# A group-normalised convolution on eight cores: first filter half from a second queue, norm product later, more idle products

## The chip, the cores and the metric

The kernel runs on all 8 cores of one Trainium2 chip, one image of the batch of eight to each core. The metric is the device time in microseconds of the slowest core. Times inside an execution are microseconds from the start of a core's span. PE is TensorE, PEld its weight load, DVE VectorE, ACT ScalarE, POOL GpSimd, SP SyncE.

## What is computed

```python
# x: (8, 256, 80, 80), W0: (256, 256, 3, 3), lora_A: (8, 2304), lora_B: (256, 8)
A_kern = lora_A.reshape(8, 256, 3, 3)
def conv_lora(x):                      # 3x3, padding 1
    low = conv(x, A_kern)
    return conv(x, W0) + 2.0 * einsum('or,brhw->bohw', lora_B, low)
def gn(v, G=32, eps=1e-5):             # mean and variance over 8 channels x 80 x 80
    ...
    return ((g - m) / sqrt(s + eps)).reshape(v.shape)
out = x + conv_lora(gn(x))
```

The low-rank part is folded into the filter: W0 + 2 B A is one 3x3 filter, and the kernel convolves once.

## The kernel before, in words

Each core loads its whole image (two halves of 128 channels on the partitions, c = 0 and 1) and the whole filter (256 input channels, again as two halves of 128, 9 taps, 256 output channels). The convolution goes over rows in tiles of four output rows: six combinations of input rows (points) are multiplied by six combinations of the three filter rows, and the products are put together to four rows. Image half (top, bottom) and pair of points make six units. Input and filter stand in two float16 parts each, a rounded one (`u` and `w_hi`) and a remainder (`w_lo`), and every product of float32 accuracy is three products: hi x hi, hi x lo, lo x hi. These are the 882 products of L986, 588 of them with `w_hi`.

All engines run programs written by hand, whose order is the order of the code, and semaphores tie them together. The change lies in the first 33 us, ahead of the first convolution product:

- SyncE (L318 to L327) waits for GpSimd's zeros and issues three transfers of the low-rank factors (`lora`, in the space of `common`), then the four of the filter (`load_w`, for each half taps 0 to 5 and taps 6 to 8, W_PARTS), then the ten of x (`load_x`).
- TensorE (L943 to L975): sixteen idle products (`warm`, 128 x 256, zeros) at the start; then ten low-rank products (L960), one for two taps of a filter half, five to a half. A product is float32 and runs as two passes. Low-rank product n writes bank n % 8 of the accumulator memory. Ahead of product 6 stands the norm product (L954), `ones` times `squares`, which adds up the sums of squares over the partitions. After the ten come the two sum products of the first normalisation (L970) and twelve idle products (L975), then the convolution.
- ScalarE takes sums of squares of the factors (L407) and of the four filter parts (`w_square_sum`, L414) as they land, then statistics of half of x, in turn with rounding the filter (`round_w`, L436). The first rounding waits for the scale.
- VectorE adds the low-rank products to the filter (`merge`, L556). A merge waits for its product and until ScalarE has squared that part of the filter. `take_w_scale` (L688 to L704) makes from the norm product the power of two by which the filter is scaled. `lo_w(n)` (L710) makes the remainder of tap row n, which needs the rounded one. `take_pieces` takes statistics of the other half of x, `take_first_moments` (from L620) aggregates those of c = 0 and waits twice for a sum product, with a slot for other work in each wait (`between`).

So the mean of c = 0 comes after all merges, the scale, the first remainder and eight statistics, in VectorE's order. Then come the centring, the row combinations and the rounding of c = 0, the same for c = 1, and from there the convolution of TensorE goes on without pause. The program of VectorE around the change:

```python
for n in range(MERGES + 1):
    merge(n)
take_w_scale()
merge(6)
lo_w(0)
merge(7)
take_pieces(0, range(2))
merge(8)
take_pieces(0, range(2, PIECES))
merge(9)
take_pieces(0, range(PIECES, len(DVE_PIECES[0])))
take_first_moments(lambda: lo_w(1), lambda: None)
```

Of the kernel before, what the change touches and what calls it, by code (L numbers as in the profile page):

```python
# [16 lines left out]
ALU = mybir.AluOpType  # L17
# [8 lines left out]
P = 128  # L26
CH, H, W = 256, 80, 80
NC = CH // P
# [6 lines left out]

WARM_BANK, WARM_PRODUCTS, WARM_COLS = 3, 12, 256
EARLY_BANK, EARLY_PRODUCTS = 7, 16
# [75 lines left out]
def build(nc, x, w0t, lora_t, out):  # L113
# [3 lines left out]
    with ExitStack() as ctx:  # L117
# [179 lines left out]
        def w_part(w, n):  # L297
            c, j = W_ORDER[n]
            return w[:, c, j, :, :].rearrange("p t n -> p (t n)")
# [4 lines left out]
        def _(sp):  # L304
# [5 lines left out]
            def load_x(c):  # L310


                for n, (half, slot_row, r0, r1) in enumerate(((0, 1, 0, 20), (0, 21, 20, 40), (1, 1, 40, 60),
# [9 lines left out]
                         ).then_inc(lora_loaded, 16)  # L323
            for c in range(NC):
                load_w(c)
            for c in range(NC):
# [63 lines left out]
        def _(act):  # L390
# [83 lines left out]


            act.wait_ge(consts_ready, CONSTS)
            nc.scalar.activation(root_first[:], eps_tiny[:], ACT.Sqrt)
# [62 lines left out]
        def _(dve):  # L540
# [165 lines left out]

            def lo_w(n):

                dve.wait_ge(whi_ready, n + 1)
                nc.vector.scalar_tensor_tensor(out=w_part(w_lo, n), in0=g_tile(n), scalar=w_scale[:],  # L710
                                               in1=w_part(w_hi, n), op0=ALU.mult, op1=ALU.subtract
                                               ).then_inc(wlo_ready, 1)

# [127 lines left out]
            for n in range(MERGES + 1):  # L841
                merge(n)
            take_w_scale()
            merge(6)
            lo_w(0)
            merge(7)
            take_pieces(0, range(2))
            merge(8)
            take_pieces(0, range(2, PIECES))
            merge(9)  # L850
            take_pieces(0, range(PIECES, len(DVE_PIECES[0])))
            take_first_moments(lambda: lo_w(1), lambda: None)
            take_scale(0, lambda: centre(0, 0, 0), lambda: start_transform(0, 0, 0, 0),
# [16 lines left out]
            end_transform(0, 1, 1)  # L870
            for n in range(2, FOLDED):
                lo_w(n)
            start_transform(1, 0)
# [65 lines left out]
        def _(pe):  # L939
# [6 lines left out]
            for n in range(NC * MERGES):  # L946
                c, m = n // MERGES, n % MERGES
                rows, cols = (2 * RANK, 2 * CH) if m < MERGES - 1 else (RANK, CH)
                if n == MERGES + 1:

                    pe.wait_ge(merged, NORM_BANK + 1)
                    pe.wait_ge(consts_ready, CONSTS)
                    pe.wait_ge(squares_ready, 2 * NC + 2)
                    nc.tensor.matmul(ps[:, NORM_BANK, NORM_COL:NORM_COL + 2 * NC + 2], ones[:], squares[:],  # L954
                                     start=True, stop=True).then_inc(norm2_ready, 1)
                if n >= 8:

                    pe.wait_ge(merged, n - 7)
                at = 2 * m * CH + c * P
                nc.tensor.matmul(ps[:, n % 8, 0:cols], lora[0:rows, at:at + P], lora_bb[0:rows, 0:cols],  # L960
                                 start=True, stop=True).then_inc(delta_ready, 1)
# [4 lines left out]
            pe.wait_ge(groups_ready, P // 32)  # L966
            pe.wait_ge(w_scale_ready, 1)
            for n, (rows, columns) in enumerate(((turn_in[:, 0:2], slice(0, 2)), (dev_in[:, 0:1], slice(2, 3)))):
                pe.wait_ge(sums_wanted, n + 1)
                nc.tensor.matmul(ps[:, NORM_BANK, NORM_COL + columns.start:NORM_COL + columns.stop], group_ones[:], rows,  # L970
                                 start=True, stop=True).then_inc(sums_ready, 1)

            pe.wait_ge(merged, WARM_BANK + 1)
            for _ in range(WARM_PRODUCTS):
                nc.tensor.matmul(ps[:, WARM_BANK, 0:WARM_COLS], warm[:, 0:P], warm[:, P:], start=True, stop=True)  # L975
# [110 lines left out]
```

## Time and profile before

| | |
|---|---|
| time, median of 3 runs | 188.75 us (188.58 to 188.89) |
| time of the profiled execution | 188.69 us |
| its span, slowest core (3) | 186.9 us |
| spans of the 8 cores | 185.3 to 186.9 us |
| busy: PE / DVE / ACT | 169.5 / 166.5 / 83.0 us |
| share of PE in the chain that ended last | 72% |
| transfers: factors, filter half, x half | 152 KB in three, 1152 KB in two, 3200 KB in five |
| read from HBM / written | 9.07 / 6.55 MB |

How to read it: the span goes from the first to the last instruction of a core; the device time of the execution holds 1.8 us more than the slowest span. TensorE is busy for nine tenths of the span, so an average over the span says that TensorE is the bound; but in its first sixth TensorE's work is waiting, idle products and low-rank products at a lower clock, and the chain that ended last goes through other engines there. The stage, not the average, has to be read.

### The profile page before, as it was taken

To read this page: it belongs to the slowest core of one execution; us is meant where nothing else is said; L and a number is where in the kernel's file an instruction comes from. 1 tells how busy PE (TensorE), PEld (TensorE's weight loads), DVE (VectorE), ACT (ScalarE), POOL (GpSimd) and SP (SyncE) were. 2 spreads that over 40 slices of the span, in tenths; PEclk is the share of its full clock that TensorE was granted. 3 is DMA by queue.
4 is the path that set the end of the run, shared out by engine and by line. 5 is a ranking of instruction groups with operands and counts; after the bars stand their busy time and mean duration, and the time that the engine had idled before them with its cause. 6 is when DMAs were issued, how large, how long until landed. Compare 5 with 4: busy or idle time off the path is not lost.

```text
span 186.9 us, 2353 instructions; the slowest of 8 cores (185.3 to 186.9 us)
## 1 busy us (share of the span) xinstructions
PE 169.5 (91%) x936; PEld 96.4 (52%) x936; DVE 166.5 (89%) x204; ACT 83.0 (44%) x90; POOL 3.5 (2%) x43
## 2 busy tenths in 40 slices
PE   7855917999999999999999999999999999999980
PEld 4312314455555555555555555555555555555570
DVE  3063998899999999999999999999999999999982
ACT  3838887797769564634374080014550111000000
POOL 5000001000000000000000000000000000000000
PEclk9955555699999999999999999999999999999999
DMA  3999998000000000000000000000000000664727
GB/s 74 274 293 330 325 350 290 10 0 0 2 0 0 4 0 0 0 4 0 0 0 4 0 0 2 0 4 0 0 0 0 4 0 0 260 263 182 307 107 288
DMA packets 2938, 15.76 MB, mean 84 GB/s; under 512 B 344, under 2 KB 352, under 8 KB 2528
## 3 DMA queue, kind: packets, MB, share of 16 engines
q1 hardware_dynamic: 2928, 15.62, 24.0%
q8 instruction: 7, 0.11, 0.2%
q14 instruction: 3, 0.02, 0.0%
HBM read 9.07 MB, written 6.55 MB: 84 GB/s over the span
## 4 chain that ended last, share of the span: by engine, by line
PE 72%; DVE 15%; DMA 5%; issue 2%; ACT 2%; SPq 1%; POOL 0%; DVEq 0%; POOLq 0%
PE ps L986 70%; DMA w_full<-w0t_dram 5%; DVE stats L585 4%; DVE xs L935 2%; DVE common L738 1%; DVE t_rows L754 1%; ACT w_lo L414 1%; DVE w_full L556 1%; PE ps L960 1%; DVE w_lo L710 1%; DVE xs L682 1%; ACT u L460 1%; DVE u L774 1%; SPq L307 0%; PE ps L970 0%
## 5 line engine op out<-in xcount | busy, mean ns | idle before, releaser
L986 PE MATMUL ps<-u,w_hi 128*128 128x395 f16 (+3 forms) x588 | 104.7, 333 | 1.5 <-ACT u L460 1.5
L986 PEld LDWEIGHTS ps<-u,w_hi 128*128 128x128 f16 x588 | 57.5, 99 | 44.2 <-issue 3.4
L986 PE MATMUL ps<-u,w_lo 128*128 128x395 f16 (+3 forms) x294 | 53.9, 329 | 0.0
L986 PEld LDWEIGHTS ps<-u,w_lo 128*128 128x128 f16 x294 | 28.6, 98 | 20.2
L472 ACT ACTIVATE prod<-ps,bias,evac_scale 128x800 f32<-128x800 f32 x16 | 15.5, 1013 | 28.1 <-PE ps L986 15.1
L450 ACT ACTIVATE u<-t_rows,row_scale 128x1600 f16<-128x1600 f32 (+1 forms) x12 | 18.2, 1516 | 13.2 <-DVE t_rows L764 9.6
L774 DVE SCALAR_TENSOR_TENSOR u<-t_rows,row_scale,u 128x1600 f16<-128x1600 f32 (+1 forms) x14 | 22.7, 1642 | 1.2 <-ACT u L460 0.7
L738 DVE SCALAR_TENSOR_TENSOR common<-xs 128x1600 f32<-128x1600 f32 (+2 forms) x16 | 22.5, 1403 | 0.0
L556 DVE SCALAR_TENSOR_TENSOR w_full<-ps,w_full 128x512 f32<-128x512 f32 (+1 forms) x10 | 6.0, 632 | 9.9 <-ACT w_lo L414 8.9
L960 PE MATMUL ps<-common 16*128 16x512 f32 (+1 forms) x20 | 12.9, 811 | 0.7 <-DMA common<-lora_dram 0.7
L804 DVE SCALAR_TENSOR_TENSOR xs<-prod,xs 128x800 f32<-128x800 f32 x12 | 11.2, 984 | 0.0
L470 ACT ACTIVATE prod<-ps,evac_scale 128x800 f32<-128x800 f32 x4 | 3.7, 928 | 16.3 <-PE ps L986 16.3
L836 DVE TENSOR_TENSOR xs<-prod,xs 128x1600 f32<-128x1600 f32 x6 | 10.8, 1822 | 0.1
L427 ACT ACTIVATE xs<-xs,neg_mean 128x1600 f32<-128x1600 f32 (+2 forms) x7 | 10.7, 1539 | 0.1
L935 DVE SCALAR_TENSOR_TENSOR xs<-ps,evac_scale,xs 128x400 f32<-128x400 f32 (+2 forms) x20 | 9.3, 542 | 0.6 <-PE ps L986 0.6
L960 PEld LDWEIGHTS ps<-common 16*128 16x128 f32 (+1 forms) x20 | 5.1, 262 | 6.8 <-issue 5.4
L761 DVE SCALAR_TENSOR_TENSOR t_rows<-common 128x800 f32<-128x800 f32 x8 | 7.9, 993 | 0.3
L585 DVE BATCH_NORM_STATS2 stats<-xs 128x6 f32<-128x400 f32 x16 | 8.1, 562 | 0.0
L436 ACT ACTIVATE w_hi<-w_full,w_scale 128x768 f16<-128x768 f32 x8 | 7.2, 924 | 1.8 <-DVE w_full L576 1.7
L754 DVE SCALAR_TENSOR_TENSOR t_rows<-xs,common 128x400 f32<-128x400 f32 (+2 forms) x8 | 7.9, 987 | 0.1
L925 DVE SCALAR_TENSOR_TENSOR xs<-ps,evac_scale,xs 128x800 f32<-128x800 f32 x8 | 7.8, 1045 | 0.1
L764 DVE SCALAR_TENSOR_TENSOR t_rows<-common 128x800 f32<-128x800 f32 x8 | 7.9, 985 | 0.0
(93 smaller groups left out, 99.7 us busy)
## 6 DMA issues: line engine op xcount, KB each, us to landing
xs<-x_dram SPq DMA_DIRECT2D x6, 800.0 KB, 17.8
out_dram<-xs SPq DMA_DIRECT2D x3, 1600.0 KB, 5.7
xs<-x_dram SPq DMA_DIRECT2D x4, 400.0 KB, 19.7
w_full<-w0t_dram SPq DMA_DIRECT2D x2, 768.0 KB, 7.8
out_dram<-xs SPq DMA_DIRECT2D x1, 800.0 KB, 3.6
w_full<-w0t_dram SPq DMA_DIRECT2D x2, 384.0 KB, 8.8
out_dram<-xs SPq DMA_DIRECT2D x1, 480.0 KB, 3.6
out_dram<-xs SPq DMA_DIRECT2D x1, 320.0 KB, 3.1
```

What stands on the lines that cost most here:

```text
L427: nc.scalar.activation(rows, rows, ACT.Identity, bias=neg_mean[:, c:c + 1]).then_inc(act_centred, 1)
L450: nc.scalar.activation(flat(u[:, s % 2, c, 0, tiles_of(g)]), flat(t_rows[:, c, tiles_of(g)]), ACT.Identity, scale=row_scale[:, c:c + 1]).t ...
L472: nc.scalar.activation(dst, src, ACT.Identity, scale=evac_scale[:, j:j + 1], bias=bias[:, SHARE_OF[j], co:co + 1]).then_inc(prod_ready, 1)
L585: nc.vector.bn_stats(stats[:, c, at:at + 2, :].rearrange("p n k -> p (n k)"), quarter(c, q)[:, piece * PIECE:(piece + 1) * PIECE]).then_in ...
L738: nc.vector.scalar_tensor_tensor(out=both_points(common[:, c, tiles], k), in0=two_rows(half, c, near, tiles, k), scalar=scalar, in1=two_ro ...
L754: nc.vector.scalar_tensor_tensor(out=both_points(t_rows[:, c, tiles], k), in0=two_rows(half, c, 0, tiles, k), scalar=A2 * B2, in1=both_poi ...
L774: nc.vector.scalar_tensor_tensor(out=flat(u[:, s % 2, c, 1, tiles_of(g)]), in0=flat(t_rows[:, c, tiles_of(g)]), scalar=row_scale[:, c:c + ...
L804: nc.vector.scalar_tensor_tensor(out=y, in0=plane(part[:, co, :]), scalar=scalar, in1=y, op0=ALU.mult, op1=ALU.add).then_inc(y_done, 1)
L836: nc.vector.tensor_tensor(y, part.rearrange("p c (t w) -> p c t w", w=W), y, ALU.add).then_inc(y_done, 1)
L935: nc.vector.scalar_tensor_tensor(out=y, in0=src, scalar=evac_scale[:, at + row:at + row + 1], in1=y, op0=ALU.mult, op1=ALU.add).then_inc(y ...
L960: nc.tensor.matmul(ps[:, n % 8, 0:cols], lora[0:rows, at:at + P], lora_bb[0:rows, 0:cols], start=True, stop=True).then_inc(delta_ready, 1)
L986: return nc.tensor.matmul(plane(ps[:, bank_of(k, co) + bank, 0:(t1 - t0) * W])[:, :, o0:o1], w[:, ci, UNITS[s][1][k], kw, co * P:(co + 1) ...
```

## The change

The first filter half is sent from ScalarE's queue, as ScalarE's first instructions; SyncE sends the factors, then the second half and x. On TensorE the norm product moves from behind six low-rank products to behind eight; 28 idle products are put ahead of the two sum products, and 14 in place of 12 behind them. On VectorE merge 6 moves ahead of the scale, merges 7 to 9 close up behind it, remainder 1 moves ahead of the second four statistics, and remainder 2 comes, in two halves, into the two slots of `take_first_moments`.

```diff
-WARM_BANK, WARM_PRODUCTS, WARM_COLS = 3, 12, 256
+WARM_BANK, WARM_PRODUCTS, WARM_COLS = 3, (28, 14), 256
...
-            for c in range(NC):
-                load_w(c)
+            load_w(1)
             for c in range(NC):
                 load_x(c)
...
+            for part, (t0, t1) in enumerate(W_PARTS):
+                act.dma_start(w_full[:, 0, t0:t1, :], w0t[0:P, t0:t1, :]).then_inc(w_loaded[0][part], 16)
             act.wait_ge(consts_ready, CONSTS)
             nc.scalar.activation(root_first[:], eps_tiny[:], ACT.Sqrt)
...
-            def lo_w(n):
+            def lo_w(n, part=slice(0, TAP_COLS)):
 
                 dve.wait_ge(whi_ready, n + 1)
-                nc.vector.scalar_tensor_tensor(out=w_part(w_lo, n), in0=g_tile(n), scalar=w_scale[:],
-                                               in1=w_part(w_hi, n), op0=ALU.mult, op1=ALU.subtract
-                                               ).then_inc(wlo_ready, 1)
+                ins = nc.vector.scalar_tensor_tensor(out=w_part(w_lo, n)[:, part], in0=g_tile(n)[:, part],
+                                                     scalar=w_scale[:], in1=w_part(w_hi, n)[:, part], op0=ALU.mult,
+                                                     op1=ALU.subtract)
+                if part.stop == TAP_COLS:
+                    ins.then_inc(wlo_ready, 1)
...
             for n in range(MERGES + 1):
                 merge(n)
+            merge(6)
             take_w_scale()
-            merge(6)
+            merge(7)
             lo_w(0)
-            merge(7)
-            take_pieces(0, range(2))
             merge(8)
-            take_pieces(0, range(2, PIECES))
             merge(9)
+            take_pieces(0, range(PIECES))
+            lo_w(1)
             take_pieces(0, range(PIECES, len(DVE_PIECES[0])))
-            take_first_moments(lambda: lo_w(1), lambda: None)
+            take_first_moments(lambda: lo_w(2, slice(0, TAP_COLS // 2)), lambda: lo_w(2, slice(TAP_COLS // 2, TAP_COLS)))
...
-            for n in range(2, FOLDED):
-                lo_w(n)
+            lo_w(3)
...
-                if n == MERGES + 1:
+                if n == 8:
 
                     pe.wait_ge(merged, NORM_BANK + 1)
...
             pe.wait_ge(groups_ready, P // 32)
             pe.wait_ge(w_scale_ready, 1)
+            pe.wait_ge(merged, WARM_BANK + 1)
+            for _ in range(WARM_PRODUCTS[0]):
+                nc.tensor.matmul(ps[:, WARM_BANK, 0:WARM_COLS], warm[:, 0:P], warm[:, P:], start=True, stop=True)
             for n, (rows, columns) in enumerate(((turn_in[:, 0:2], slice(0, 2)), (dev_in[:, 0:1], slice(2, 3)))):
                 pe.wait_ge(sums_wanted, n + 1)
...
-            pe.wait_ge(merged, WARM_BANK + 1)
-            for _ in range(WARM_PRODUCTS):
+            for _ in range(WARM_PRODUCTS[1]):
                 nc.tensor.matmul(ps[:, WARM_BANK, 0:WARM_COLS], warm[:, 0:P], warm[:, P:], start=True, stop=True)
```

The order of the instructions on TensorE from its start to the idle products (`common` is the factors, `squares` the norm product's input, `turn_in` and `dev_in` the sums'), before:

```order
L943 MATMUL ps<-warm 128x256 x16
L960 MATMUL ps<-common 128x512 x4
L960 MATMUL ps<-common 128x256
L960 MATMUL ps<-common 128x512
L954 MATMUL ps<-squares,ones 128x6
L960 MATMUL ps<-common 128x512 x3
L960 MATMUL ps<-common 128x256
L970 MATMUL ps<-turn_in,group_ones 128x2
L970 MATMUL ps<-dev_in,group_ones 128x1
L975 MATMUL ps<-warm 128x256 x12
```

And in the changed kernel:

```order
L946 MATMUL ps<-warm 128x256 x16
L963 MATMUL ps<-common 128x512 x4
L963 MATMUL ps<-common 128x256
L963 MATMUL ps<-common 128x512 x3
L957 MATMUL ps<-squares,ones 128x6
L963 MATMUL ps<-common 128x512
L963 MATMUL ps<-common 128x256
L973 MATMUL ps<-warm 128x256 x28
L976 MATMUL ps<-turn_in,group_ones 128x2
L976 MATMUL ps<-dev_in,group_ones 128x1
L980 MATMUL ps<-warm 128x256 x14
```

Eight low-rank products stand ahead of the norm product where six stood, and 28 idle products between the last two and the sums. On VectorE, from the making of the scale to the first sum's use (`stats` are the statistics of x, `w_full<-ps` a merge, `w_lo` a remainder), before:

```order
L704 TENSOR_SCALAR w_scale<-w_inverse 128x1
L556 SCALAR_TENSOR_TENSOR w_full<-ps,w_full 128x512
L710 SCALAR_TENSOR_TENSOR w_lo<-w_full,w_scale,w_hi 128x768
L556 SCALAR_TENSOR_TENSOR w_full<-ps,w_full 128x512
L585 BN_STATS stats<-xs 128x6 x2
L556 SCALAR_TENSOR_TENSOR w_full<-ps,w_full 128x512
L585 BN_STATS stats<-xs 128x6 x2
L556 SCALAR_TENSOR_TENSOR w_full<-ps,w_full 128x256
L585 BN_STATS stats<-xs 128x6 x4
L620 BN_AGGR turn_in<-stats 128x2
L710 SCALAR_TENSOR_TENSOR w_lo<-w_full,w_scale,w_hi 128x768
L624 TENSOR_SCALAR neg_mean<-ps 128x1
```

And in the changed kernel:

```order
L706 TENSOR_SCALAR w_scale<-w_inverse 128x1
L558 SCALAR_TENSOR_TENSOR w_full<-ps,w_full 128x512
L712 SCALAR_TENSOR_TENSOR w_lo<-w_full,w_scale,w_hi 128x768
L558 SCALAR_TENSOR_TENSOR w_full<-ps,w_full 128x512
L558 SCALAR_TENSOR_TENSOR w_full<-ps,w_full 128x256
L587 BN_STATS stats<-xs 128x6 x4
L712 SCALAR_TENSOR_TENSOR w_lo<-w_full,w_scale,w_hi 128x768
L587 BN_STATS stats<-xs 128x6 x4
L622 BN_AGGR turn_in<-stats 128x2
L712 SCALAR_TENSOR_TENSOR w_lo<-w_full,w_scale,w_hi 128x384
L626 TENSOR_SCALAR neg_mean<-ps 128x1
```

Between the scale and the aggregation stand three merges where four stood, and two remainders where one stood; behind the aggregation half a remainder where a whole one stood.

## Rows read from the trace of the kernel before

**Rows 1.** Cores: span and mean granted clock

```profile
core 3: 186.9 us, clock 0.925
...
core 4: 185.3 us, clock 0.919
...
core 7: 186.6 us, clock 0.992
```

**Rows 2.** Chain that ended last, core 3: start us, us, what

```profile
3.51 10.19 DMA w_full<-w0t_dram
...
13.72 2.41 ACT w_lo L414 x4
...
16.27 0.56 PE ps L954 x2
...
49.15 129.30 PE ps L986 x762
```

**Rows 3.** Timeline, core 3: start, us, engine, line, op, tiles, count [idle before]

```profile
0.73 1.28 ACT L477 ACT_TABLE_LOAD   x1 [0.73 <-PEq L1079]
...
2.59 2.09 SPq L307 DMA_DIRECT2D w_full<-w0t_dram  x4
...
5.40 6.58 PE L960 MATMUL ps<-common 16*128 16x512 f32 x12 [0.69 <-DMA common<-lora_dram]
...
9.94 0.84 ACT L414 ACTIVATE w_lo<-w_full 128x768 bf16<-128x768 f32 x1 [0.32 <-DMA w_full<-w0t_dram]
...
18.63 0.33 PEld L960 LDWEIGHTS ps<-common 16*128 16x128 f32 x1 [0.53 <-issue]
...
19.48 0.33 PEld L960 LDWEIGHTS ps<-common 16*128 16x128 f32 x1 [0.53 <-issue]
```

**Rows 4.** Timeline, core 7: low-rank products and norm product

```profile
5.46 9.75 PE L960 MATMUL ps<-common 16*128 16x512 f32 x12 [0.74 <-DMA common<-lora_dram]
...
16.19 0.56 PE L954 MATMUL ps<-squares,ones 128*128 128x6 f32 x2 [0.98 <-ACT w_lo L414]
```

**Rows 5.** Timeline, core 4 (norm product), then core 5 (low-rank products, norm product)

```profile
14.88 0.57 PE L954 MATMUL ps<-squares,ones 128*128 128x6 f32 x2 [2.61 <-ACT w_lo L414]
...
5.43 7.09 PE L960 MATMUL ps<-common 16*128 16x512 f32 x12 [0.71 <-DMA common<-lora_dram]
...
16.39 0.56 PE L954 MATMUL ps<-squares,ones 128*128 128x6 f32 x2 [3.87 <-ACT w_lo L414]
```

**Rows 6.** Stretches of core 3: us, busy and count by engine, PEclk, DMA

```profile
core 3: us, PE busy (x) PEld busy (x) DVE busy (x) ACT busy (x) POOL busy (x), PEclk, DMA share, GB/s
5.30:8.60 3.30, 3.20 (x8) 1.49 (x9) 0.00 (x0) 3.15 (x5) 0.00 (x0) 1.00 1.04 268
8.70:28.00 19.30, 10.67 (x17) 4.47 (x16) 13.37 (x32) 14.07 (x20) 0.44 (x2) 0.50 0.99 322
```

**Rows 7.** Timeline of VectorE, core 3, from the scale to the first aggregation

```profile
17.96 0.15 DVE L704 TENSOR_SCALAR w_scale<-w_inverse 128x1 f32<-128x1 f32 x1
...
18.93 0.69 DVE L556 SCALAR_TENSOR_TENSOR w_full<-ps,w_full 128x512 f32<-128x512 f32 x1 [0.82 <-PE ps L960]
...
19.54 1.01 DVE L710 SCALAR_TENSOR_TENSOR w_lo<-w_full,w_scale,w_hi 128x768 f16<-128x768 f32 x1
...
23.91 0.41 DVE L556 SCALAR_TENSOR_TENSOR w_full<-ps,w_full 128x256 f32<-128x256 f32 x1
...
24.24 2.00 DVE L585 BATCH_NORM_STATS2 stats<-xs 128x6 f32<-128x400 f32 x4
...
26.34 0.40 DVE L620 BATCH_NORM_AGGREGATE turn_in<-stats 128x2 f32<-128x54 f32 x1
```

**Rows 8.** Timeline of TensorE, core 3: first sum, idle products, first convolution products

```profile
26.88 0.56 PE L970 MATMUL ps<-turn_in,group_ones 128*128 128x2 f32 x2 [3.79 <-DVE turn_in L620]
...
28.56 2.72 PE L975 MATMUL ps<-warm 128*128 128x256 f16 x12
...
32.42 1.83 PE L986 MATMUL ps<-u,w_hi 128*128 128x400 f16 x5 [1.15 <-ACT u L460]
```


## The prediction

> **What bounds the kernel now.** I read the spans of the cores first [rows 1], then the chain that ended last [rows 2], then the timeline of the first 33 us, engine by engine [rows 3 to 8]. The chain has two halves. From 49.15 us TensorE runs 762 products without a gap for 129.30 us [rows 2]; the change does not touch them. So the time is decided by when that block can start, and this is settled by one string of steps: the last filter rows land (13.70), ScalarE squares them (to 16.13), TensorE adds the squares up in the norm product (16.27), VectorE makes the scale of the filter from it, and then VectorE alone goes on, additions, filter remainders and statistics, to the mean of the first half (26.34) and to the first convolution product at 32.42 [rows 2, 7, 8].
>
> That the norm product sets the end is seen by comparing cores. On core 4 it stands at 14.88, 1.39 us ahead of core 3's 16.27, and core 4's span, 185.3, is 1.6 us shorter [rows 1, 2, 5]. A microsecond at the norm product is a microsecond at the end, nearly one for one. Every step of the change is therefore priced by what it does to that product or to the string behind it.
>
> One more thing has to be seen before the sum: the rate of the low-rank products. On core 3 the six products ahead of the norm product (12 passes) take 6.58 us, on core 7 9.75 us [rows 3, 4]. On core 3 the granted clock was full (2.4 GHz) until about 8.65 and half (1.2 GHz) from then on, although TensorE was busy with these products all the while [rows 6]; the sixteen idle products at the start had gone before. Core 7 shows a mean of 0.992, but that is not to be believed: its passes last what core 3's last at half clock (0.85 us from one weight load to the next, [rows 3]), so it ran them all at 1.2 GHz. Core 5, with 7.09, lies near core 3 [rows 5], and so do the other five; core 7 alone got no full clock there. Before, this did not matter: core 7's six products ended at 15.21, and the norm product waited for the squares until 16.19 [rows 4].
>
> **The change, part by part.**
>
> Filter from ScalarE's queue: SyncE issues the filter at 2.59, behind three issues for the factors; its four issues take 2.09, so one is some 0.4 to 0.5 and the factors' begin at about 1.3 [rows 3]. ScalarE has nothing to wait for and can issue at about 0.7, where its table load stood [rows 3], so the stream of filter and x starts up to 1.9 us earlier; the factors' own transfers now lie inside it, so I take 1.4. The second filter half then lands at about 12.3 and the squares end at about 14.8, in place of 16.13 [rows 2]. On ScalarE two issues of that length come ahead of the table load; ScalarE waits for the factors until after 5 anyway, so this costs nothing.
>
> Factors: they are issued when they were, but no longer alone. Their landing starts the low-rank products at 5.40 to 5.46 [rows 3, 4]. At least they land as before; at most they land with the first filter half, which came at 9.94 [rows 3] and moves up by 1.9 to 8.0, so up to 2.6 us later. I take 0.4 later, near the lower end: the rows of before show one queue only, and there the factors' few bytes, 152 KB, come through in the time of their issues and one landing.
>
> The Trainium skill (DMA: Bandwidth & Descriptors, Queues, rings and completion order) says that a DMA engine with work on several queues goes round them, but finishes a whole packet of several descriptors of one before it turns to the next. By that the factors would stand behind what each engine holds of the filter half, the sum would be the third rival's 192.2 and not the 190.8 below, and no run here has had two queues to show which.
>
> Norm product behind eight products: two more products of two passes stand ahead of it, 4 x 0.855 = 3.42 us at half clock [rows 3]. On core 3 they would end at 5.40 + 6.58 + 3.42 = 15.40, on core 5 at 5.43 + 7.09 + 3.42 = 15.94, on core 7 at 5.46 + 9.75 + 3.42 = 18.63 [rows 3 to 5]. The squares are there at 14.8. So **the norm product now waits for TensorE's own products and not for the squares**, and the earlier filter buys nothing past this point. On a core like 7, with the factors 0.4 later, it stands at 19.03 where it stood at 16.19: +2.84.
>
> VectorE behind the scale: before, from the scale (17.96 + 0.15 = 18.11) to the first mean's aggregation at 26.34 it took 8.23, with 0.82 of waiting for a product [rows 7]. Now: an addition 0.69, some 0.3 until ScalarE has rounded the first tap row, remainder 1.01, additions 0.69 and 0.41, four statistics 2.00, a remainder 1.01, four statistics 2.00: 8.1. The wait and one addition are gone, but the second remainder, which used to hide behind the first sum product, now stands ahead of the aggregation. So **-0.1** only. The half remainders that take its place hide behind the two sum products (0.56 each, [rows 8]); if those ran at full clock, the halves of about 0.5 would be the longer part.
>
> Idle products: 28 at 2.72 / 12 = 0.227 [rows 8] are 6.4 us. They start 0.56 + 1.71 + 0.86 = 3.1 after the norm product's start and end 9.5 after it; the first sum is wanted 1.84 + 8.1 + 0.5 = 10.4 after it, so they hide with 0.9 to spare. They can bring the clock to full for the sum products; the two stand on the path, each at most 0.25 shorter. Bounds 0 and -0.5, I take **-0.3**. The 14 behind them are 3.2 us and fit between the second sum and the first convolution product, 28.56 to 32.42 [rows 8]. What they give the convolution does not show while the second half of the input is what TensorE waits for.
>
> Remainder 2 taken out of the later work costs and gives nothing there: TensorE is dense from 49.15 on.
>
> Sum for a core like 7: 2.84 - 0.1 - 0.3 = +2.4 on a span of 186.6 [rows 1], 189.0, and the profiled run's 188.69 lies 1.8 above its span of 186.9: **190.8 us**. That run is 0.06 below the median of 188.75, so both stand for the same.
>
> **The rivals.**
>
> *Faster: the clock is up on every core and the factors land as before.* Then the norm product stands at 15.4 to 15.9 in place of 16.27 to 16.39 (cores 3 and 5, [rows 2, 5]); the slowest core gains 0.45 there, 0.1 on VectorE, 0 to 0.3 at the sums: 187.9 to 188.2, and 188.0 taken. For it: seven of eight cores were up in this execution. Against it: the slowest core counts, and the eighth suffices. It decides where the low-rank products end before 16.2 on all cores. Chance 0.22.
>
> *No change: the clock is up on all, the factors 0.4 late.* A late start also loses full-clock time, so 0.4 becomes 0.8: 16.74 on core 5 for 16.39, +0.35 - 0.1 - 0.25: 188.7. Chance 0.13.
>
> *The factors wait behind the filter half.* Each DMA engine works off what it holds of the half before it takes the factors; they land about 2.0 late, near 7.5, on every core. Then all eight products run at half clock on a core like 7 and nearly all on the others: 7.46 + 9.75 + 3.42 = 20.6, +4.4, less 0.4, on 186.6 and with 1.8 added: 192.4 on a core like 7, up to a microsecond less where some full clock is left; 192.2 taken. For it: the half is on its way 0.6 us before the first factor is issued. Against it: the factors are 152 KB against the half's 1152. Chance 0.20. The rule of the Trainium skill cited at the factors makes this rival its own outcome.
>
> *The change as summed*, 190.8, keeps 0.45; its own range is 189.7 to 191.6, from the factors 0 to 0.8 late and the sums.
>
> **The numbers.** The likeliest case gives 190.8. The range of 187.9 to 192.5 takes in the unchanged case, most of the faster one and most of the factor rival. A measurement here can tell about 0.2%, 0.38 us. Faster 0.22 and no change 0.13 are those two rivals; slower is 0.45 + 0.20 = 0.65.
>
> **What would show it.** Right: on the slowest core the norm product starts right at the end of the eighth low-rank product, with no idle time that ScalarE's squares end, at 17.5 or later; aggregation about 9.9 after it; the filter squares done before 15.2; the first low-rank product between 5.4 and 6.2. Wrong, to the fast side: the norm product released by the squares, or standing before 16 on all cores; to the slow side: a first low-rank product after 7. If the norm product is late and the end is not, the one-for-one link that I read between cores is wrong.

## The result, and the profile after

The changed kernel takes 195.46 us (median of 6 runs, lowest 194.94) against 188.82 us for the kernel before, timed beside it: a ratio of 1.0341, 95% interval 1.0324 to 1.0357. It is slower, as forecast, but by 6.6 us between the medians (6.4 by the ratio) and not by the 2.0 of the forecast's 190.8, and it lies outside the range that ended at 192.5. In the profiled execution cores 2 and 3 were granted a clock of 0.81 for most of their span and took 218 us, so the rows below come from its other cores and from a second profile of the same kernel, and executions of that kind are left out of every ratio, though the medians still hold them.

Spans and mean granted clocks of the changed kernel, first profile:

```profile
core 0: 191.5 us, clock 0.941
...
core 5: 193.6 us, clock 0.994
```

The same in the second profile, whose time is 195.52 us:

```profile
core 1: 193.7 us, clock 0.982
core 2: 191.4 us, clock 0.988
```

These answer to [rows 1]: even the shortest, 191.4, is 4.5 us above the longest of before. The chain that ended last, core 5 of the first profile (start us, us, what):

```profile
2.13 8.93 DMA common<-lora_dram
11.10 13.16 PE ps L963 x16
24.26 0.52 PE ps L957 x2
...
56.18 129.31 PE ps L991 x762
```

Set it beside [rows 2]. The block of 762 products is as long as it was (129.31 for 129.30 us) and starts 7 us later than on core 3 before. What has changed is the head of the chain. Before, it began with the filter's transfer and went through ScalarE's squares to the norm product. Now it begins with the transfer of the **factors**, 8.93 us of it, and goes through TensorE's own products. Filter and squares do not occur in it. The engines' timeline of core 5 (ACTq and SPq are the sequencers, which issue transfers; w_lo<-w_full are ScalarE's squares of the filter):

```profile
1.12 3.59 PE L946 MATMUL ps<-warm 128*128 128x256 f16 x16 [1.12 <-DVE warm L842]
0.74 0.87 ACTq L477 DMA_DIRECT2D w_full<-w0t_dram  x2
1.28 0.38 SPq L319 DMA_DIRECT2D common<-lora_dram  x1
...
2.13 1.14 SPq L322 DMA_DIRECT2D common<-lora_dram  x1
...
3.31 1.00 SPq L307 DMA_DIRECT2D w_full<-w0t_dram  x2
...
11.10 13.16 PE L963 MATMUL ps<-common 16*128 16x512 f32 x16 [6.38 <-DMA common<-lora_dram]
11.14 2.12 ACT L406 ACTIVATE t_rows<-common 8x2304 bf16<-8x2304 f32 x1 [8.01 <-DMA common<-lora_dram]
...
17.42 0.83 ACT L413 ACTIVATE w_lo<-w_full 128x768 bf16<-128x768 f32 x1
24.19 0.59 PE L957 MATMUL ps<-squares,ones 128*128 128x6 f32 x2
25.91 0.15 DVE L706 TENSOR_SCALAR w_scale<-w_inverse 128x1 f32<-128x1 f32 x1
27.57 4.72 PE L973 MATMUL ps<-warm 128*128 128x256 f16 x28
33.87 0.40 DVE L622 BATCH_NORM_AGGREGATE turn_in<-stats 128x2 f32<-128x54 f32 x1
34.32 0.38 PE L976 MATMUL ps<-turn_in,group_ones 128*128 128x2 f32 x2 [2.04 <-DVE turn_in L622]
...
39.46 0.84 PE L991 MATMUL ps<-u,w_hi 128*128 128x400 f16 x4 [2.18 <-ACT u L459]
```

Read it from the brackets. TensorE stood idle for 6.38 us and ScalarE for 8.01 us, and the same transfer ended both waits; the first low-rank product is at 11.10 where it was at 5.43 [rows 5]. On the other cores of both profiles it stands between 8.8 and 11.3. The norm product at 24.19 has no bracket: it follows the eighth product at once, and the last squares row (it starts at 17.42 and is followed only by its 0.18 us read-out, to 18.33) had been over for 5.9 us. The three issues of the factors begin where they began on this core before, at 1.28, 1.7 and 2.1; only the third is longer, 1.14 for 0.41.

Where the factors were meanwhile is seen in the transfers of core 5 in its first 14 us (queue rows: packets, MB, share; issue rows: count, KB, median us from issue to landing; q10 carries ScalarE's transfers):

```profile
q1 hardware_dynamic: 461, 2.08, 49.5%
q10 hardware_dynamic: 288, 1.18, 33.9%
...
w_full<-w0t_dram ACTq DMA_DIRECT2D x1, 768.0 KB, 7.0
w_full<-w0t_dram SPq DMA_DIRECT2D x1, 768.0 KB, 9.1
w_full<-w0t_dram ACTq DMA_DIRECT2D x1, 384.0 KB, 9.7
```

The second part of the first filter half, issued at about 1.2, took 9.7 us, so it landed at 10.9; the factors landed with it, at 11.1. Before, on the same core, that part was issued at 3.04 and took 7.7 us: it was there at 10.7, with an issue 1.9 us later. Over all cores the half is complete at 8.6 to 11.0 in the two profiles of the change, and was at 8.9 to 10.7 before. So the earlier issue brought the whole half hardly earlier (by core from 1.5 us earlier to 1.1 later), and the factors came as late as the half. That holds core by core: in both profiles the first low-rank product starts 0.2 to 0.8 us behind the landing of the half's second part, whether that is early (8.7 on core 4, the product at 8.88) or late (10.9 on core 5). The half's data run on this core from 1.79 us, and the first piece of the factors follows only at 5.28; until 5.2 the transfers are those of ScalarE's queue alone, and they fill 62.1% of that stretch of the engines' time, which is nearly all of it from 1.79 on:

```profile
q10 hardware_dynamic: 145, 0.80, 62.1%
```

The first two issues of the factors lasted as before and were over by 2.1, so what waited stood behind the issue. Whether it stood in the DMA engines themselves or on the way to them no run here tells.

What did come earlier is the second half, behind the factors on SyncE's queue. Its first part, issued at 3.31, took 9.1 us and landed at 12.4; before, ScalarE's squares of that part (core 5) waited for it until 13.85:

```profile
13.85 1.48 ACT L414 ACTIVATE w_lo<-w_full 128x1536 bf16<-128x1536 f32 x1 [1.68 <-DMA w_full<-w0t_dram]
```

So the stream did move up, by 1.4 us on this core, and bought nothing, because TensorE and ScalarE both stood waiting for the factors.

The price on TensorE: core 0 of the first profile, the full-clock stretch that the idle products had brought (e7 below, with one of them, has none) and the stretch of the eight products (us, busy and count by engine, PEclk, DMA share, GB/s):

```profile
5.00:8.20 3.20, 0.00 (x0) 0.00 (x0) 0.00 (x0) 0.00 (x0) 0.00 (x0) 1.00 1.00 229
8.90:22.00 13.10, 13.10 (x17) 5.15 (x17) 4.48 (x7) 8.72 (x14) 0.43 (x2) 0.50 0.97 321
```

The clock was full from 5.00 to 8.20, as in [rows 6], but TensorE had nothing to do. When the factors came, on this core almost as early as on any, the clock was at half again (0.50, 1.2 GHz), and the sixteen passes took 13.1 us. So it is on every core of both profiles: 13.16 us.

### The profile page after: what moved, and what is told of

It is laid out like the page before. It is cut to its first block, busy times and chain, and to the rows that moved or that the text cites. A ratio compares the mean times of both kernels' runs of the same rounds, so it can differ in the third digit from the quotient of the medians.

```text
span 218.5 us, 2414 instructions; the slowest of 8 cores (191.5 to 218.5 us)
## 1 busy us (share of the span) xinstructions
PE 201.8 (92%) x966; PEld 108.1 (49%) x966; DVE 167.2 (76%) x205; ACT 82.5 (38%) x90; POOL 3.3 (2%) x43
## 3 DMA queue, kind: packets, MB, share of 16 engines
q10 hardware_dynamic: 288, 1.18, 2.2%
## 4 chain that ended last, share of the span: by engine, by line
PE 80%; DVE 12%; DMA 4%; issue 2%; ACT 1%; SPq 0%; POOL 0%; DVEq 0%; POOLq 0%
PE ps L991 72%; PE ps L963 7%; DMA common<-lora_dram 4%; DVE stats L587 3%; DVE xs L938 2%; DVE common L742 1%; DVE t_rows L758 1%; DVE w_lo L712 1%; DVE xs L684 1%; ACT u L459 1%; DVE u L778 1%; DVE w_full L558 0%; POOL common L351 0%; PE ps L957 0%; DVE turned L593 0%
## 5 line engine op out<-in xcount | busy, mean ns | idle before, releaser
L991 PE MATMUL ps<-u,w_hi 128*128 128x395 f16 (+3 forms) x588 | 121.4, 369 | 2.6 <-ACT u L459 2.6
L991 PEld LDWEIGHTS ps<-u,w_hi 128*128 128x128 f16 x588 | 62.4, 107 | 56.7 <-issue 2.4
L991 PE MATMUL ps<-u,w_lo 128*128 128x395 f16 (+3 forms) x294 | 63.5, 370 | 0.0
L991 PEld LDWEIGHTS ps<-u,w_lo 128*128 128x128 f16 x294 | 31.4, 107 | 26.8
L963 PE MATMUL ps<-common 16*128 16x512 f32 (+1 forms) x20 | 16.1, 987 | 5.4 <-DMA common<-lora_dram 5.4
L963 PEld LDWEIGHTS ps<-common 16*128 16x128 f32 (+1 forms) x20 | 6.3, 327 | 13.4 <-issue 7.3
L808 DVE SCALAR_TENSOR_TENSOR xs<-prod,xs 128x800 f32<-128x800 f32 x12 | 11.2, 986 | 0.0
L426 ACT ACTIVATE xs<-xs,neg_mean 128x1600 f32<-128x1600 f32 (+2 forms) x7 | 10.7, 1541 | 0.1
L712 DVE SCALAR_TENSOR_TENSOR w_lo<-w_full,w_scale,w_hi 128x768 f16<-128x768 f32 (+1 forms) x9 | 8.0, 915 | 0.4 <-ACT w_hi L435 0.4
L765 DVE SCALAR_TENSOR_TENSOR t_rows<-common 128x800 f32<-128x800 f32 x8 | 7.9, 991 | 0.3
```

What stands on the lines that cost most here:

```text
L426: nc.scalar.activation(rows, rows, ACT.Identity, bias=neg_mean[:, c:c + 1]).then_inc(act_centred, 1)
L712: ins = nc.vector.scalar_tensor_tensor(out=w_part(w_lo, n)[:, part], in0=g_tile(n)[:, part], scalar=w_scale[:], in1=w_part(w_hi, n)[:, par ...
L808: nc.vector.scalar_tensor_tensor(out=y, in0=plane(part[:, co, :]), scalar=scalar, in1=y, op0=ALU.mult, op1=ALU.add).then_inc(y_done, 1)
L991: return nc.tensor.matmul(plane(ps[:, bank_of(k, co) + bank, 0:(t1 - t0) * W])[:, :, o0:o1], w[:, ci, UNITS[s][1][k], kw, co * P:(co + 1) ...
```

## The experiments

The expectations name three theories. Q: the factors wait on the DMA engines behind whole pieces of the filter half that the other queue put there first. P: what costs is the norm product's place behind eight products, whatever the queues do. S: the two queues share the rate evenly, and the factors are slow for that alone. "First low-rank product" is the factors' landing as TensorE sees it.

**e1: the rest of the change without the queue.** ScalarE issues nothing; SyncE sends factors, first half, second half.

```diff
-            load_w(1)
+            for c in range(NC):
+                load_w(c)
...
-            for part, (t0, t1) in enumerate(W_PARTS):
-                act.dma_start(w_full[:, 0, t0:t1, :], w0t[0:P, t0:t1, :]).then_inc(w_loaded[0][part], 16)
```

> The changed kernel with the filter's first half sent by SyncE again, behind the factors; all else of the change stays. Theory Q (the loss is the queue: the factors come after the filter half, so the low-rank products start late and run at half clock): first low-rank product back at 5.2 to 5.7 us on all cores, norm product at 15.4 to 15.9 on cores whose clock is up there and near 18.6 on cores where it is not; 188.0 to 191.0 us, by whether the slowest core is of the second kind. Rival P (the loss is mostly the two more products ahead of the norm product): 193 us or more.

190.31 us; ratio to before 1.0049 [1.0034, 1.0063]. TensorE of core 5, then of core 0:

```profile
5.66 13.16 PE L962 MATMUL ps<-common 16*128 16x512 f32 x16 [0.94 <-DMA common<-lora_dram]
18.76 0.59 PE L956 MATMUL ps<-squares,ones 128*128 128x6 f32 x2
...
5.34 10.19 PE L962 MATMUL ps<-common 16*128 16x512 f32 x16 [0.62 <-DMA common<-lora_dram]
16.36 0.56 PE L956 MATMUL ps<-squares,ones 128*128 128x6 f32 x2 [0.83 <-ACT w_lo L414]
```

The factors are back at 5.3 to 5.7 on all cores. Two cores, 5 and 7, have no full clock there, as their sixteen passes take 13.16 us, and their norm products, at 18.76 and 18.57, follow the eighth product; on cores 0, 1, 2, 3 and 6 the clock was up for part of the products, and the norm product, at 15.3 to 16.7, comes with the end of the squares or at most 1.0 us behind it. (Core 4, at 188.5 as long as core 5, waited for data: its squares ended at 17.13, and x came late behind them.) Cores 5 and 7 are the case that the forecast called likeliest; the slowest span is 188.5 where the forecast's sum had 189.0. So with Q's part taken out the rest costs 0.9 us of the 6.2 to 6.4 (by the ratios of e5 and of the result); P as the whole cause falls.

**e2: the queue alone.** The kernel before, with only the first half moved to ScalarE's queue.

```diff
-            for c in range(NC):
-                load_w(c)
+            load_w(1)
...
+            for part, (t0, t1) in enumerate(W_PARTS):
+                act.dma_start(w_full[:, 0, t0:t1, :], w0t[0:P, t0:t1, :]).then_inc(w_loaded[0][part], 16)
```

> The kernel before with nothing but the filter's first half sent from ScalarE's queue at once. Theory Q: first low-rank product at 9 to 11 us, its six products at half clock (9.4 us), norm product near 20.5 on the slowest core in place of 16.4: 192.5 to 193.5 us. Rival P: 189.5 us or less, since only six products stand ahead of the norm product.

193.16 us; ratio 1.0204 [1.0190, 1.0218], 3.9 us slower with everything else as before. First low-rank products at 8.98 to 11.23. Core 3:

```profile
11.23 9.75 PE L961 MATMUL ps<-common 16*128 16x512 f32 x12 [6.51 <-DMA common<-lora_dram]
20.91 0.59 PE L955 MATMUL ps<-squares,ones 128*128 128x6 f32 x2
...
31.56 0.56 PE L971 MATMUL ps<-turn_in,group_ones 128*128 128x2 f32 x2 [3.79 <-DVE turn_in L621]
```

Core 3 of the changed kernel, second profile, has its factors at the same moment:

```profile
11.25 13.16 PE L963 MATMUL ps<-common 16*128 16x512 f32 x16 [6.53 <-DMA common<-lora_dram]
24.34 0.59 PE L957 MATMUL ps<-squares,ones 128*128 128x6 f32 x2
...
34.48 0.38 PE L976 MATMUL ps<-turn_in,group_ones 128*128 128x2 f32 x2 [1.12 <-DVE turn_in L622]
```

The pair prices the rest of the change where the factors are late. The norm product moves by 3.43 us (3.42 in the forecast), the first sum by only 2.92; the remaining steps give back more, the first convolution product moves from 37.19 to 39.66, 2.47, and the span from 191.3 to 193.7, 2.4. In e1 the same edits cost 0.9. The two parts do not add: late factors take the full clock and the squares' cover away on all cores, and then every core pays for the two more products.

**e3: ScalarE issues the half a little later.** The two issues go behind the table load and the first root, to 2.04 us, when SyncE has issued two of the factors' three transfers.

```diff
-            for part, (t0, t1) in enumerate(W_PARTS):
-                act.dma_start(w_full[:, 0, t0:t1, :], w0t[0:P, t0:t1, :]).then_inc(w_loaded[0][part], 16)
             act.wait_ge(consts_ready, CONSTS)
             nc.scalar.activation(root_first[:], eps_tiny[:], ACT.Sqrt)
+            for part, (t0, t1) in enumerate(W_PARTS):
+                act.dma_start(w_full[:, 0, t0:t1, :], w0t[0:P, t0:t1, :]).then_inc(w_loaded[0][part], 16)
```

> The changed kernel with ScalarE's two transfers issued behind its table load and first root (at about 2.3 us, when SyncE has issued the factors or nearly) in place of ahead of them (0.7 us). Theory Q (order decides: a DMA engine finishes what it holds of the filter half first): the factors come first again, first low-rank product at 5.3 to 6.3 us, time as without the second queue or a few tenths better, 187.8 to 191.0 us. Rival S (the factors are late because two queues share the bandwidth): first low-rank product at 8 us or later, 194 us or more.

191.40 us; ratio 1.0108 [1.0091, 1.0124]. 1.3 us of delay at the issue bring the first low-rank products from 8.8 to 11.3 back to 5.67 to 6.69. S, which asked for 8 or later, falls; an even share also does not fit the first 5.2 us above, in which the factors got nothing. The time is a little above what was expected, as most cores still run the products at half clock. Core 5:

```profile
11.10 1.48 ACT L413 ACTIVATE w_lo<-w_full 128x1536 bf16<-128x1536 f32 x1 [1.75 <-DMA w_full<-w0t_dram]
...
13.72 0.84 ACT L413 ACTIVATE w_lo<-w_full 128x768 bf16<-128x768 f32 x1 [1.04 <-DMA w_full<-w0t_dram]
```

The first half, on a queue of its own, is there at 11.1 and 13.7 on this core, later than on SyncE's one queue (9.8 and 10.7 on the same core before): it shares the engines with the second half and x. Without the head start the second queue brought the half later, not earlier.

**e4: the half in nine pieces** of 128 KB, from ScalarE at the start.

```diff
-                act.wait_ge(w_loaded[c][part], 16)
+                act.wait_ge(w_loaded[c][part], 16 * ((t1 - t0) if c == 0 else 1))
...
-                act.dma_start(w_full[:, 0, t0:t1, :], w0t[0:P, t0:t1, :]).then_inc(w_loaded[0][part], 16)
+                for t in range(t0, t1):
+                    act.dma_start(w_full[:, 0, t:t + 1, :], w0t[0:P, t:t + 1, :]).then_inc(w_loaded[0][part], 16)
```

> The changed kernel with the filter's first half sent from ScalarE's queue as nine transfers of one tap (128 KB each) in place of two of six and three taps. Theory Q (an engine finishes a whole transfer's share of one queue before it turns to the other): the factors get their turn behind one tap at a time, first low-rank product at 6 to 8 us, 190 to 193.5 us. Rival S (shared bandwidth): 9 to 11 us as in the changed kernel, 195 us.

198.29 us; ratio 1.0474 [1.0457, 1.0491]. The time was missed by 5 us, the landing not: first low-rank products at 6.27 to 7.53. Core 5, TensorE and then ScalarE:

```profile
6.94 13.16 PE L964 MATMUL ps<-common 16*128 16x512 f32 x16 [2.22 <-DMA common<-lora_dram]
26.91 0.57 PE L958 MATMUL ps<-squares,ones 128*128 128x6 f32 x2 [6.82 <-ACT w_lo L413]
...
0.74 5.46 ACTq L478 DMA_DIRECT2D w_full<-w0t_dram  x9
...
23.54 0.84 ACT L413 ACTIVATE w_lo<-w_full 128x768 bf16<-128x768 f32 x1 [6.04 <-DMA w_full<-w0t_dram]
```

With small pieces on ScalarE's queue the factors wait less. But now the filter's own pieces take turns with SyncE's large transfers (384 to 800 KB each), and the last are there only at 23.54, so that the squares set the norm product, at 26.91. Both facts fit taking turns by pieces, where the queue with the larger piece gets the larger part: in this core's first 24 us SyncE's queue moved 5.00 MB and ScalarE's 1.18. Under S the filter's 1152 KB, with half of the 258 GB/s that this core moved in its first 24 us, would have taken some 9 us and been in by 11 (an estimate).

**e5: the changed kernel once more**, beside the next three.

> The changed kernel itself, beside the others on the same chip. 6 to 7 us above the kernel before; factors' first product at 9 to 11 us on every core, norm product 13.1 us behind it.

195.47 us; ratio 1.0326 [1.0311, 1.0341]; first low-rank products at 8.79 to 11.25. Its rows were shown above.

**e6 and e7: the clock.** e1 with 22 and with one idle product at the start, in place of 16.

```diff
-EARLY_BANK, EARLY_PRODUCTS = 7, 16
+EARLY_BANK, EARLY_PRODUCTS = 7, 22
```

> The changed kernel with the filter's first half back on SyncE's queue, and 22 early idle products in place of 16, so that TensorE is busy until the factors land. Theory Q with clock (what is left of the loss there, 1.1 us, are the cores whose eight low-rank products run at half clock): full clock at the first low-rank products on all eight cores, norm product at 15.4 to 16.8 on all of them, released by the squares; 0.3 to 1.0 us below the kernel before. Rival P (two more products cost wherever they stand): 0.5 to 1.5 us above the kernel before, as without the six idle products.

> The changed kernel with the filter's first half back on SyncE's queue, and one early idle product in place of 16. Theory Q with clock: no core has full clock at the low-rank products, norm product at 18.3 to 18.8 on all eight, 1.3 to 2.2 us above the kernel before. Rival P: the same time as with 16, 1.1 us above.

e6: 190.27 us; ratio 1.0041 [1.0022, 1.0060]; the executions fall into two groups, four at 189.09 to 189.46 and seven at 190.25 to 190.71. The profiled one is of the first, and in it all eight cores had some full clock at the products. Its core 5:

```profile
5.93 9.79 PE L962 MATMUL ps<-common 16*128 16x512 f32 x16
16.30 0.56 PE L956 MATMUL ps<-squares,ones 128*128 128x6 f32 x2 [0.58 <-ACT w_lo L414]
```

In executions of the second group single cores span 188.5 to 188.9 and the others at most 187.7, as cores without and with the clock do in e1; none of these was profiled. So where all cores had the clock the rest of the change equals the kernel before (189.28 there); it does not beat it by the 0.3 to 1.0 us that was expected. e7 has two times, 190.43 and 190.44 us; all cores had half clock, by their passes (13.16 us), and norm products at 18.44 to 18.78 (core 7):

```profile
5.69 13.16 PE L962 MATMUL ps<-common 16*128 16x512 f32 x16 [4.17 <-DMA common<-lora_dram]
18.78 0.59 PE L956 MATMUL ps<-squares,ones 128*128 128x6 f32 x2
```

That is e1's time too: one core without the clock costs as much as eight without it. The 1.15 us above before lie just under the 1.3 expected.

**e8: the kernel before with one idle product** at the start, the same edit on the other kernel.

> The kernel before with one early idle product in place of 16. Six products at half clock end near 15.2, ahead of the squares: norm product where it was, time within 0.4 us of the kernel before. If the clock at the low-rank products is worth something there too, slower by 1 us or more.

189.25 us; ratio 0.9991 [0.9972, 1.0010]. Core 5:

```profile
5.49 9.75 PE L960 MATMUL ps<-common 16*128 16x512 f32 x12 [3.97 <-DMA common<-lora_dram]
16.67 0.56 PE L954 MATMUL ps<-squares,ones 128*128 128x6 f32 x2 [1.44 <-ACT w_lo L414]
```

On this core six products at half clock end 1.44 us ahead of the squares: in the kernel before, the clock at the low-rank products cost nothing, as the prediction read it from core 7 [rows 4].

**e9: e1 with the norm product back behind six products**, the scale ahead of the seventh addition.

```diff
-                if n == 8:
+                if n == MERGES + 1:
...
-            merge(6)
             take_w_scale()
+            merge(6)
             merge(7)
```

> The rest of the change with the filter back on SyncE's queue (as in e1), but with the norm product back behind six low-rank products and the scale ahead of the seventh addition. Theory: of the rest of the change only the norm product's place costs time, and only on a core whose clock was not up; six products at half clock end near 15.3, ahead of the squares near 16.2, so every core's norm product stands at 14.8 to 17.2 and is released by the squares, and the time is the kernel before's within 0.5 us, 188.7 to 189.6. Rival: the order of VectorE behind the scale costs too, because the first remainder waits for ScalarE's rounding, which now comes behind a statistic that itself waits for x: scale to aggregation 8.5 to 8.9 on most cores where it was 8.2, and the time 0.3 to 0.8 us above the kernel before although no norm product is late.

Slower than e1, by 0.3% and with intervals only just apart: 190.82 to 191.05 us, ratio 1.0081 [1.0064, 1.0098]. The norm products came as the theory had them, at 15.7 to 17.3, released by the squares on every core; yet from the scale to the aggregation it took some 10.4 us where it had been 8.2 [rows 7]. The rival is right that VectorE's order costs, but the cost is larger than it said and comes from another wait. VectorE of core 3:

```profile
20.00 0.69 DVE L557 SCALAR_TENSOR_TENSOR w_full<-ps,w_full 128x512 f32<-128x512 f32 x1 [0.82 <-PE ps L962]
21.71 0.69 DVE L557 SCALAR_TENSOR_TENSOR w_full<-ps,w_full 128x512 f32<-128x512 f32 x1 [1.02 <-PE ps L962]
...
24.27 0.42 DVE L557 SCALAR_TENSOR_TENSOR w_full<-ps,w_full 128x256 f32<-128x256 f32 x1 [0.16 <-PE ps L962]
```

The additions now stand close behind the scale, and the products that they need come at half clock behind the norm product: 0.82 + 1.02 + 0.16 = 2.0 us of waits, of which before showed only the 0.82, because a remainder and statistics lay between the additions; with the second remainder, 1.0, ahead of the aggregation that makes up the 2.1. So the new order on VectorE needs the norm product behind eight; the two moves belong together, and the place alone cannot be undone for a gain.

**e10 and e11: the stream from SyncE earlier.** The kernel before (e10) and e9 (e11) with the second factor transfer, which does not touch the zeros, issued ahead of the wait for them.

```diff
+            sp.dma_start(lora[RANK:2 * RANK, 0:LORA_PART * CH],
+                         lora_t[:, 1:1 + LORA_PART, :].rearrange("r t n -> r (t n)")).then_inc(lora_loaded, 16)
             sp.wait_ge(zeros_ready, 1)
             sp.dma_start(lora[0:RANK, 0:LORA_B + CH], lora_t.rearrange("r t n -> r (t n)")).then_inc(lora_loaded, 16)
-            sp.dma_start(lora[RANK:2 * RANK, 0:LORA_PART * CH],
-                         lora_t[:, 1:1 + LORA_PART, :].rearrange("r t n -> r (t n)")).then_inc(lora_loaded, 16)
```

> The kernel before with one edit: SyncE issues the second factor transfer ahead of its wait for GpSimd's zeros, as it does not touch them; order of work on the other engines as before. Theory: the stream of factors, filter and x starts one issue earlier, 0.4 us; the squares and the norm product move up by 0.3 to 0.45 and the end one for one: 0.3 to 0.45 us below the kernel before (about 188.8 for 189.2). Rival: the second landing of the filter is set by the rate of the transfers and not by their issue, and the time is the kernel before's within 0.2 us.

> e9 with the factor transfer ahead of the wait as in e10. If the rest of the change but for the norm product's place costs nothing, 0.3 to 0.8 us below the kernel before, as the sums at full clock and the shorter VectorE string come on top of the earlier stream; if VectorE's order costs, it lies above e10 by what e9 lies above the kernel before.

e10: ratio 0.9981 [0.9969, 0.9994], about 0.36 us below the kernel before, the only kernel here that is faster than it, and by little. Core 7:

```profile
0.74 0.40 SPq L318 DMA_DIRECT2D common<-lora_dram  x1
...
4.76 9.75 PE L960 MATMUL ps<-common 16*128 16x512 f32 x12
16.36 0.56 PE L954 MATMUL ps<-squares,ones 128*128 128x6 f32 x2 [1.85 <-ACT w_lo L414]
```

The factors land 0.7 earlier, the filter is issued at 2.06 for 2.59; but the squares of this profile (14.8 to 16.5 over the cores) are not earlier than those of before (14.7 to 16.2). The gain has the expected size, and its way through the squares is not shown by one profile. e11 (190.31 and 190.72 us, ratio 1.0061 [1.0039, 1.0083]) lies above e10 by 0.8%, as e9 lies above before: its second branch.

## Why the prediction was right or wrong

The sign was right, and that TensorE's own products would come to set the norm product; the size was wrong through **one term, the landing of the factors**. The forecast's own sign of a miss to the slow side, a first low-rank product after 7, is what came: 8.8 to 11.3.

- *Factors* ("I take 0.4 later", bounds 0 and 2.6). Measured +5.7 on core 5 (5.43 to 11.10) and +3.5 to +5.8 over the cores of both profiles. Both the value and the bound failed. The bound argued that the factors land at the latest with the first half, and that was nearly so (11.1 and 10.9); but it let the half move up with its issue, from 9.94 to 8.0, and it landed at 10.9 (8.6 to 11.0 over the cores). The 0.4 itself was taken from rows of a single queue. e1, e2 and e3 show that the other queue's head start is what does it: 5.3 to 5.7 without it, 9.0 to 11.2 with it alone, 5.7 to 6.7 when ScalarE issues 1.3 us later.
- *Third rival* (factors wait behind the half, 0.20). Its mechanism is the one that happened. It was under-sized for the same reason, "near 7.5" for 8.8 to 11.3, so that 192.2 came out and not 195. The rule of the Trainium skill (DMA: Bandwidth & Descriptors, Queues, rings and completion order), that an engine goes round its queues but finishes a packet before it turns, agrees with e3 (5.7 to 6.7), e4 (6.3 to 7.5) and core 5's first 5.2 us, which hold the half's data alone. Its price in this kernel is the 3.5 to 5.8 us above.
- *Filter earlier* (second half at 12.3, squares end at 14.8). The landing came: 12.4 on core 5, 10.9 to 12.7 over the cores of the first profile and 11.4 to 13.8 in the second, for 12.3 to 13.8 before. The end of the squares did not: 16.1 to 18.5. ScalarE "waits for the factors until after 5 anyway" became a wait to 11.14, and the filter's squares came behind it. That two issues on ScalarE cost nothing by themselves stands.
- *Two more products*, 3.42 us at half clock: 3.43 between e2 and the change. Put with the true landing the working gives 11.10 + 9.75 + 3.42 = 24.27; the row says 24.19.
- *VectorE*, -0.1: core 5 has 33.87 - 26.06 = 7.81 for 8.23, so -0.4. The instructions are those that I counted, and the wait for the rounding is there (0.39 for 0.3); but I added durations as the rows print them, and each row starts some 0.08 before the one ahead ends, so that the sum of 8.1 was 0.3 too long. On cores that have the norm product early it goes the other way (e1, core 0: scale 18.20, aggregation 27.10, 8.9), since ScalarE then takes a statistic first and VectorE waits 1.48 for the rounding.
- *Sums*, -0.3 (0 to -0.5): from the aggregation to the first convolution product 5.59 for 6.09 on core 5, -0.50; a sum is 0.38 for 0.56. The 28 idle products hid with 2.04 to spare.
- *One for one*: on core 5 the norm product moved by 7.80, the products' start at the convolution by 6.91 (32.55 to 39.46), which is 7.80 less the 0.4 and the 0.5, and the span by 6.9. The link holds.
- *The sum without its failed term*: on core 7 of e1 the norm product moved by 2.38 (16.19 to 18.57; 2.84 in the forecast, with the factors 0.4 late), 0.9 came back on VectorE and at the sums (0.4 in the forecast), and the span grew by 1.4, from 186.6 to 188.0. So where the factors landed on time, the sum's +2.4 was still 1.0 too much, half at the norm product and half behind it.

What stays open is why the half, and the factors with it, land up to 2.4 us apart on cores that issue at the same time.

## What to carry to other kernels

Issue a small transfer that a chain begins with ahead of bulk transfers, on every queue: here a second queue did not let it pass, and a head start of 0.5 to 1.4 us for the bulk cost it 3.5 to 5.8. Price a transfer moved to another queue by what else the engines carry, not by its issue; here the moved half was complete hardly earlier, and what came a microsecond earlier behind it was of no use while both engines waited for the factors. When a landing moves, look at what the engine behind it loses besides the time itself: here the full-clock stretch ran out, and sixteen passes took 13.2 us that can take about 10.

## What was not expected of the hardware

- 152 KB of factors, issued 0.5 to 1.4 us behind 1152 KB on another queue, were there after 7.5 to 10 us; with that half in 128 KB pieces after 5.0 to 6.3; with the half issued at 2.04, behind two of their three issues, after 4.4 to 5.4; with one queue, before and in e1, after 3.9 to 4.4 (all from the first issue at 1.28 to the first low-rank product).
- Nine issues on ScalarE's queue took 5.46 us, 0.61 each, where two took 0.87; and its pieces fell far behind a queue with transfers of 384 to 800 KB.
- A mean clock near 1 is not a core that was fast throughout: core 5 shows 0.994 and ran its eight products in 13.16 us, as core 0 did at a granted 0.50.
